# AdaLN layer with a quantized projection: results kept in y, an earlier first batch, h on four strips, fewer accumulating DMA pieces

## The chip, the cores and the metric

One Trainium2 chip, one of its cores. The metric is the device time of one execution in microseconds; the lower the better. Times come from three runs and from one profiled execution, whose span runs from the first to the last instruction.

## What is computed

x is (8, 1024, 512) in float32, cond (8, 512). For each batch a 512x512 layer is made out of cond and applied; then the result is quantized to fp8 steps with one scale over the whole tensor, and projected:

```python
ae = layernorm(cond, ln_g, ln_b)
h = gelu(ae @ w1 + b1)                       # exact gelu
xw = h @ w2 + b2                             # (8, 2*512*8)
x_a, x_b = split(xw); reshape to (b, 512, 8)
layer = base_layer + einsum('bdr,bkr->bdk', x_a, x_b)
y = x + einsum('btc,bco->bto', x, layer)
y_q, y_scale = quant_fp8(y)                  # scale from max|y| of the whole tensor
w_q, w_scale = quant_fp8(weight)
out = x + bf16(y_q @ w_q.T * (y_scale * w_scale) + bias)
```

The maximum over all of y means that no projection can begin before every y is made.

## The kernel before

Arrays lie features first: 128 partitions, KC = 4 chunks of 128 features, T = 1024 columns in two halves of N = 512. y (128 KB of each partition) holds all 8 batches; x is loaded into it and replaced by the result. Each engine runs its own program in its own order, tied to the others by semaphores; there is no planner.

**Opening.** Float32 products are made of fp32r halves: ScalarE (ACT) writes the high part (`layer_hi`, `part_hi`), VectorE (DVE) the rest (`layer_lo`, `part_lo`), and TensorE (PE) runs three products hi*hi, hi*lo, lo*hi. PE first keeps itself busy with 18 products of zeros (`keep_clock`), then makes batch 0 times the base layer (`by_passes` for half 0, L986; `x_base(0)` and `x_base(1)` for half 1, L997), and between them the conditioning: `condition` (L932) gives h in 8 rows, DVE turns it (`h_sum_t`), ACT applies gelu in 8 small steps, and nine loads of w2 (`w2_in`; 2 MB tiles 0 to 6, tile 7 in two halves) feed `w2_product` (L949), with b2 added by a product with a spreading matrix (L968). `spread` (L940) lays the factors out; `a_stack`, `b_stack`, `a_own` come of it; `u_half` and `correct` (L1004, L1018) repair batch 0, whose product ran with the base layer alone. The loads are issued by SyncE (SP) in a fixed order: cond, base, x of batch 0 (first half), w1, x (second half), the w2 tiles, x of batch 1, and so on.

**Main stage.** For batches 1 to 7, `x_layer` (L1092) is 96 matmuls a batch with `layer` (L1062) between. ACT and DVE split x and the layers, keep y and take maxima.

**Second stage.** After the global maximum (L684, L810 to L824) the steps t = 0 to 7 project batch 7, 0, 1, ... 6. ACT scales half of a y (`scale_y`, L509) and turns PE's result into bf16 (`finish_ffn`, L518); DVE rounds to fp8 steps (L839, L844, L849, three passes over bf16 patterns) and scales the other half (L828). A result piece (t, j) is 128 x 1024. There are two ways out: either x was copied to `out` earlier by DMA, and GpSimd (POOL) issues an accumulating DMA of the bf16 piece onto it (L379, the pieces in `BY_DMA`), or DVE adds x from a residual buffer (`add_x`, L860) and SP stores the float32 piece (L318). 24 pieces go the first way and 8 the second. Results of t >= 1 lie in a ring of three buffers, and from t = 4 ACT waits for the accumulating DMA that read the same buffer three steps ago.

Of the kernel before, what the change touches and what calls it, by code (L numbers as in the profile page):

```python
# [6 lines left out]
B, T, D = 8, 1024, 512  # L7
RANK = 8
P = 128
# [13 lines left out]
BY_DMA = {0: (0, 1), 1: (0, 1, 2, 3), 2: (0, 1, 2, 3), 3: (0, 1, 2, 3), 4: (0, 1, 2, 3), 5: (0, 1, 2, 3), 6: (0, 1)}  # L23
BANKS = (0, 4, 2, 6)
BUFFERS = 3
# [7 lines left out]
def adaln_ffn(nc, x, cond, base, w1, b1, w2, b2, ln_g, ln_b, w, bias, out):  # L33
# [5 lines left out]
    with ctx:  # L39
# [38 lines left out]
        with early:  # L78
# [3 lines left out]
            sb("under_layer_sum0", [P, KC, D // 2], f32, early)  # L82
# [3 lines left out]
            spread_b2 = sb("spread_b2", [RANK, COLS, QUAD // B, B], f32, early)  # L86
            spread_rows = sb("spread_rows", [P, STACKS * P], f32r, early)
# [6 lines left out]
            h_sum_t = sb("h_sum_t", [P, KC, QUAD], f32, early)  # L94
# [16 lines left out]
        a_turned = layer_lo[:, 0, :]  # L111
        u_hi, u_lo = ((layer_lo[:, 1 + n, :], u_second[:, n, :]) for n in range(2))

        late = ExitStack()
        with late:


            scaled = sb("scaled", [P, 2, T], f32, late)
            resid_two = sb("resid_two", [P, 2, T], f32, late)
            ffn_ring = sb("ffn", [P, BUFFERS, KC, T], bf16, late)  # L120
# [6 lines left out]
        ps_h = ps[0:QUAD, 5, :]  # L127
# [17 lines left out]
        resid_in = {t: sem(f"resid_in{t}") for t in (B - 2, B - 1)}  # L145
# [14 lines left out]
        h_sum = sem("h_sum")  # L160
        h_turned = sem("h_turned")
        h_ready = sem("h_ready")
# [53 lines left out]
        first_added_by_dma = sem("first_added_by_dma")  # L216
        added_by_dma = [[sem(f"added_by_dma{n}_{j}") for j in range(KC)] for n in range(BUFFERS)]
# [25 lines left out]
        def resid(t, j):  # L243

            return {0: y[:, LAST, j, :], B - 2: resid_two[:, j % 2, :], B - 1: resid_last[:, j, :]}[t]
# [11 lines left out]
        def _(sp):  # L257
            sp.dma_start(cond_sb, cond).then_inc(cond_in, 16)
            sp.dma_start(base_sb[:, :, :], base).then_inc(base_in, 16)
            sp.dma_start(y[:, 0, :, 0:N], x[0, :, :, 0:N]).then_inc(x_in[0], 16)  # L260
# [48 lines left out]
            for t in (0, B - 2, B - 1):  # L309
# [9 lines left out]

            sp.wait_ge(first_added_by_dma, 16 * len(BY_DMA[0]))  # L320
            for n in range(BUFFERS):
                for j in range(KC):
                    sp.wait_ge(added_by_dma[n][j], 16 * len([t for t in BY_DMA if t and t % BUFFERS == n and j in BY_DMA[t]]))
# [4 lines left out]
        def _(pool):  # L328
# [46 lines left out]
            for t, chunks in BY_DMA.items():  # L375
                for j in chunks:
# [3 lines left out]
                        .then_inc(added_by_dma[t % BUFFERS][j] if t else first_added_by_dma, 16)  # L380
# [3 lines left out]
        def _(act):  # L384
# [14 lines left out]
            def split_x_in_two(b, waits):  # L399

                for ready, count in waits:
                    act.wait_ge(ready, count)
                for kg, signal in enumerate((first_k_hi[b], x_hi)):
                    act.activation(part_hi[0][:, 2 * kg:2 * kg + 2, :], y[:, b, 2 * kg:2 * kg + 2, 0:N],
                                   ACT.Copy).then_inc(signal, 1)

            split_x_in_two(0, ((x_in[0], 16),))
# [3 lines left out]

            act.wait_ge(h_turned, 1)
            act.wait_ge(h_zero, 1)
            for k in range(KC):
                for g in range(GROUPS):
                    act.activation(h_cols[:, k, g, B * g:B * (g + 1)], h_sum_t[:, k, 0:B], ACT.Gelu,
# [68 lines left out]
            split_x_in_two(1, ((x_in[1], 16), (y_mm, 2), (u_mm, 1)))  # L485
            keep_u(1)
# [5 lines left out]
            act.activation(layer_hi[:, :, P:2 * P], layer_sum[0][:, :, P:2 * P], ACT.Copy).then_inc(layer_hi_ready, 1)  # L492
            split_layer(1, 1)
# [27 lines left out]
            def finish_half(t, j, h):  # L521

                act.wait_ge(ffn_mm, KC * t + j + h + 1)
                if h == 0:
                    act.wait_ge(added_by_dma[t % BUFFERS][j], 16 * ((t - 1) // BUFFERS))
# [3 lines left out]
            def second(t):  # L529
                for j in range(KC):  # L530
# [5 lines left out]
                    if j == (KC - 1 if t == 0 else 1) and t + 2 < B:  # L536
                        scale_y(t + 2, 0)
# [20 lines left out]
        def _(dve):  # L558
# [27 lines left out]
            for g in range(2):  # L586
                cols = slice(D // 2 * g, D // 2 * (g + 1))
                dve.wait_ge(layer_hi_ready, g + 1)
# [8 lines left out]
            split_x(0, 0)  # L597

# [5 lines left out]
            split_x(0, 1)  # L604

# [636 lines left out]
```

## Time and profile before

| | us |
|---|---|
| median of 3 runs (lowest, highest) | 307.42 (306.59, 308.2) |
| the profiled execution | 307.71 |
| its span | 305.7 |

Busy over the span: PE 280.2 us (92%), DVE 195.7 (64%), ACT 137.8 (45%), POOL 41.2 (13%). 69.42 MB were moved by DMA. The mean granted clock of TensorE was 0.977 of full speed. Busy shares mix three stages with different limits; the opening ends at about 73 us, the main stage at 228, and the last arithmetic at 294.2, which leaves more than 11 us to the end of the span in which only DMA works.

### The profile page before, as it was taken

What the parts mean: (1) busy time and instruction counts of PE and PEld (TensorE: products, weight loads), DVE (VectorE), ACT (ScalarE), POOL (GpSimd) and SP (SyncE); (2) the same over time, 40 slices, a digit from 0 to 9 for tenths busy, and PEclk for the clock granted to TensorE, in tenths of its full rate; (3) what the DMA queues carried; (4) which work ended last, traced back from release to release, by engine and by line L of the source; (5) the groups of instructions that cost most, each with busy time, mean ns of one, the idle gap of its engine ahead of it and who ended that gap; (6) DMA issues with size and microseconds to landing.
All of it is one profiled execution on the core that took longest, in us unless ns stands there. A gap on an engine that the chain in (4) does not pass through costs nothing.

```text
span 305.7 us, 3388 instructions
## 1 busy us (share of the span) xinstructions
PE 280.2 (92%) x1296; PEld 192.9 (63%) x1302; DVE 195.7 (64%) x209; ACT 137.8 (45%) x129; POOL 41.2 (13%) x47
## 2 busy tenths in 40 slices
PE   7699998999999999999999999999986989999920
PEld 2485453567887888888888888888862434444400
DVE  3735114288689597597297297288637989999540
ACT  3432002264326328326326326324008998989630
POOL 1360000000000000000000000000000447677100
PEclk9799999999999999999999999999999999999975
DMA  6999999991399000998994000000533299999997
GB/s 234 396 411 407 409 411 398 399 437 80 119 432 412 2 0 1 345 463 292 317 354 154 0 0 0 0 0 0 167 118 129 36 193 219 299 298 277 286 326 264
DMA packets 14347, 69.42 MB, mean 227 GB/s; under 512 B 1616, under 2 KB 1616, under 8 KB 12512
## 3 DMA queue, kind: packets, MB, share of 16 engines
q1 hardware_dynamic: 10288, 56.64, 48.9%
q0 software_dynamic: 3456, 12.58, 17.4%
q8 instruction: 8, 0.13, 0.2%
q10 hardware_dynamic: 592, 0.04, 0.1%
q14 instruction: 3, 0.02, 0.0%
HBM read 52.49 MB, written 29.36 MB: 268 GB/s over the span
## 4 chain that ended last, share of the span: by engine, by line
PE 81%; ACT 8%; DMA 3%; DVE 2%; issue 1%; SPq 0%; DVEq 0%
PE ps L1092 48%; PE ps L1141 13%; PE ps L986 6%; PE ps L949 4%; PE ps L997 4%; DMA y<-in_x 3%; ACT y L509 2%; PE ps L1062 2%; ACT scaled L518 1%; PE ps L932 1%; ACT ffn L518 1%; PE ps L1004 1%; ACT scaled L547 1%; DVE a_stack L757 1%; ACT scaled L549 1%
## 5 line engine op out<-in xcount | busy, mean ns | idle before, releaser
L1092 PE MATMUL ps<-part_hi,layer_hi 128*128 128x512 f32 x216 | 84.3, 390 | 0.1
L1092 PE MATMUL ps<-part_lo,layer_hi 128*128 128x512 f32 x216 | 84.1, 389 | 0.0
L1092 PE MATMUL ps<-part_hi,layer_lo 128*128 128x512 f32 x216 | 84.0, 389 | 0.0
L1141 PE MATMUL ps<-y_q,w_q 128*128 128x512 bf16 x244 | 54.0, 379 | 2.9 <-DVE y_q L849 1.5
L699 DVE TENSOR_REDUCE tile_max<-y (+1 forms) x28 | 33.8, 1214 | 29.1 <-ACT y L452 29.1
L1092 PEld LDWEIGHTS ps<-part_hi,layer_hi 128*128 128x128 f32 x216 | 40.6, 188 | 9.1 <-issue 0.8
L1092 PEld LDWEIGHTS ps<-part_hi,layer_lo 128*128 128x128 f32 x216 | 40.5, 188 | 8.5
L1092 PEld LDWEIGHTS ps<-part_lo,layer_hi 128*128 128x128 f32 x216 | 40.6, 188 | 8.0
L1141 PEld LDWEIGHTS ps<-y_q,w_q 128*128 128x128 bf16 x248 | 23.9, 98 | 33.0 <-issue 2.0
L594 DVE TENSOR_TENSOR part_lo<-y,part_hi 128x2048 fp32r<-128x2048 f32 x15 | 34.3, 2288 | 4.2 <-ACT part_hi L410 2.0
L442 ACT ACTIVATE part_hi<-y 128x2048 fp32r (+1 forms) x13 | 24.9, 1914 | 26.5 <-PE ps L1092 26.5
L459 ACT ACTIVATE layer_hi<-layer_sum 128x1024 fp32r<-128x1024 f32 x13 | 13.8, 1062 | 47.8 <-PE ps L1092 37.8
L518 ACT ACTIVATE ffn<-ps,bias_col,sc 128x1024 bf16<-128x1024 f32 x27 | 31.5, 1213 | 6.0 <-PE ps L1141 6.0
L379 POOL DMA_DIRECT2D out<-ffn x22 | 28.4, 1428 | 11.4 <-ACT ffn L518 11.3
L452 ACT ACTIVATE y<-ps 128x1024 f32 (+1 forms) x24 | 24.3, 1011 | 6.9 <-PE ps L1092 6.9
L674 DVE TENSOR_TENSOR layer_lo<-layer_sum,layer_hi 128x1024 fp32r<-128x1024 f32 x13 | 15.9, 1223 | 11.4 <-ACT layer_hi L459 11.4
L379 POOL DMA_DIRECT2D out<-scaled x2 | 3.5, 2015 | 139.8 <-ACT scaled L518 139.8
L610 DVE TENSOR_TENSOR y<-y,ps 128x1024 f32<-128x1024 f32 x8 | 9.5, 1216 | 17.6 <-PE ps L997 13.1
L839 DVE TENSOR_SCALAR y_q<-y 128x2048 int16<-128x2048 int16 x14 | 16.7, 1228 | 2.0 <-PE ps L1141 2.0
L661 DVE TENSOR_TENSOR layer_sum<-ps,base_sb 128x1024 f32<-128x1024 f32 x13 | 15.3, 1217 | 1.7 <-PE ps L1062 1.7
L509 ACT ACTIVATE y<-y,sc 128x2048 f32<-128x2048 f32 x8 | 16.0, 2024 | 0.0
L949 PE MATMUL ps<-y,h_cols 128*32 128x512 f32 x128 | 14.8, 596 | 0.0
(129 smaller groups left out, 246.0 us busy)
## 6 DMA issues: line engine op xcount, KB each, us to landing
y<-in_w SPq DMA_DIRECT2D x7, 2048.0 KB, 23.6
y<-in_x SPq DMA_DIRECT2D x6, 2048.0 KB, 10.7
out<-ffn POOLq DMA_DIRECT2D x22, 512.0 KB, 11.7
y<-in_x SPq DMA_DIRECT2D x4, 1024.0 KB, 13.0
y<-in_w SPq DMA_DIRECT2D x4, 1024.0 KB, 9.8
out<-in_x SPq DMA_DIRECT2D x2, 1024.0 KB, 25.7
resid_last<-in_x SPq DMA_DIRECT2D x1, 2048.0 KB, 7.8
out<-resid_last SPq DMA_DIRECT2D x3, 512.0 KB, 10.3
```

The lines of the kernel that those rows point to most:

```text
L379: pool.dma_start(out[t - 1 if t else LAST, :, j, :], ffn(t, j), accum_op=ALU.add)\
L442: act.activation(part_hi[h][:, :, :], y[:, b, :, N * h:N * (h + 1)], ACT.Copy).then_inc(x_hi, 1)
L452: act.activation(y[:, b, 2 * g:2 * g + 2, N * h:N * (h + 1)], ps[:, bank:bank + 2, :], ACT.Copy).then_inc(y_kept, 1)
L509: act.activation(y[:, t - 1, 2 * h:2 * h + 2, :], y[:, t - 1, 2 * h:2 * h + 2, :], ACT.Copy, scale=y_scale).then_inc(y_scaled, 1)
L518: act.activation(ffn(t, j), ps[:, BANKS[j]:BANKS[j] + 2, :].rearrange("p a n -> p (a n)"), ACT.Identity, bias=bias_col[:, j:j + 1], scale= ...
L594: dve.tensor_tensor(part_lo[h][:, :, :], y[:, b, :, N * h:N * (h + 1)], part_hi[h][:, :, :].bitcast(f32), ALU.subtract).then_inc(x_lo, 1)
L699: dve.tensor_reduce(tile_max[:, at:at + 1] if isinstance(b, int) else tile_max[:, bass.ds(at, 1)], src, AX.XY, ALU.max, apply_absolute_val ...
L839: dve.tensor_scalar(q_half(par, h).bitcast(i16), high_half(y[:, t - 1, 2 * h:2 * h + 2, :]), HALF_STEP, None, ALU.add).then_inc(q_rounded, 2)
L949: last = pe.matmul(ps[QUAD * j:QUAD * (j + 1), PRODUCT_BANK + side, :], h_cols[:, k, group, :], w2_tile(i)[:, j, kl, :], start=(group == 0 ...
L986: last = pe.matmul(ps[:, first_bank + c, :], w_part[:, k, P * c:P * (c + 1)], x_part[h][:, k, :], start=(n == 0 and k == 0), stop=(n == 2 ...
L1092: last = pe.matmul(ps[:, first_bank + c, :], w_part, x_part[h][:, k, :], start=(k == 0 and w_part is w_hi and x_part is part_hi), stop=(k ...
L1141: last = pe.matmul(ps[:, BANKS[j] + h, :], w_q[:, k, P * j:P * (j + 1)], y_q[par][:, k, N * h:N * (h + 1)], start=(k == 0), stop=(k == KC ...
```

## The change

1. **Results in y.** The ring and ACT's waits for it go. A bf16 piece of step t >= 1 is written into `y[:, t - 1, j // 2]`, whose content has been rounded by then. One semaphore `added_by_dma` counts all accumulating pieces.
2. **20 accumulating, 12 plain pieces.** `BY_DMA` loses pieces 2 and 3 of t = 5 and pieces 0 and 1 of t = 6. DVE adds those four at step 6, in front of those of t = 7. Their x is read earlier: `resid_two` (half of batch 4) and the new `resid_four` (batch 5) once the last layer is split, `resid_last` (batch 6) as before: 2.5 batches, all in the main stage.
3. **First x in two DMAs**, chunks 0 and 1 and then 2 and 3. ACT splits each when it has come. ACT makes only the left half of `layer_hi` from the base layer; DVE makes the right half.
4. **keep_clock** has 26 products in place of 18.
5. **h on four strips.** The four products of `condition` go to four strips of 32 partitions, each with its own start; ACT keeps them (`h_parts`); `turn_h`, four small matmuls with a 0/1 matrix `same_row`, sums and turns them between the two chunks of `x_base(0)`. DVE's turning of h goes. `same_row` costs DVE one small reduction.
6. **b2 as fp32r halves**, made by ACT (`b2_hi`) and DVE (`b2_lo`) and added at the head of each side, as two fp32r matmuls.
7. **Order.** `u_half(1, ...)`: chunks 0, 1 go ahead of `w2_product(7)`, chunks 2, 3 from between `layer_half(1, 4, 0)` and `correct(0)` to behind `w2_product(7)`. DVE sums the first layer columns of batch 1 ahead of splitting x of batch 1; ACT's `keep_u(1)` goes behind the first two `layer_hi` pieces. In the second stage ACT's `scale_y(2, 0)` goes ahead of the four `finish_ffn` of t = 0.

```diff
-BY_DMA = {0: (0, 1), 1: (0, 1, 2, 3), 2: (0, 1, 2, 3), 3: (0, 1, 2, 3), 4: (0, 1, 2, 3), 5: (0, 1, 2, 3), 6: (0, 1)}
+BY_DMA = {0: (0, 1), 1: (0, 1, 2, 3), 2: (0, 1, 2, 3), 3: (0, 1, 2, 3), 4: (0, 1, 2, 3), 5: (0, 1)}
...
         def ffn(t, j):
-            if t == 0:
-                return scaled[:, j // 2, T // 2 * (j % 2):T // 2 * (j % 2 + 1)].bitcast(bf16)
-            return ffn_ring[:, t % BUFFERS, j, :]
+            home = scaled[:, j // 2, :] if t == 0 else y[:, t - 1, j // 2, :]
+            return home[:, T // 2 * (j % 2):T // 2 * (j % 2 + 1)].bitcast(bf16)
...
-            sp.dma_start(y[:, 0, :, 0:N], x[0, :, :, 0:N]).then_inc(x_in[0], 16)
+            sp.dma_start(y[:, 0, 0:2, 0:N], x[0, :, 0:2, 0:N]).then_inc(first_x_in, 16)
+            sp.dma_start(y[:, 0, 2:4, 0:N], x[0, :, 2:4, 0:N]).then_inc(x_in[0], 16)
...
+            sp.wait_ge(layer_lo_ready, 2 * LAST + 2)
+            sp.dma_start(resid_two[:, :, :], x[B - 4, :, 2:4, :]).then_inc(resid_in[B - 3], 16)
+            sp.dma_start(resid_four[:, :, :], x[B - 3]).then_inc(resid_in[B - 2], 16)
+
             sp.wait_ge(y_mm, 4 * LAST + 2)
             sp.dma_start(resid_last[:, :, :], x[B - 2]).then_inc(resid_in[B - 1], 16)
-            sp.wait_ge(y_mm, 4 * B)
-            sp.dma_start(resid_two[:, :, :], x[B - 3, :, 2:4, :]).then_inc(resid_in[B - 2], 16)
...
-            for g in range(2):
-                cols = slice(D // 2 * g, D // 2 * (g + 1))
-                act.activation(layer_hi[:, :, cols], base_sb[:, :, cols], ACT.Copy).then_inc(layer_hi_ready, 1)
+            act.activation(layer_hi[:, :, 0:D // 2], base_sb[:, :, 0:D // 2], ACT.Copy).then_inc(layer_hi_ready, 2)
...
+            act.wait_ge(b2_in, 16)
+            act.activation(b2_hi, b2_sb, ACT.Copy).then_inc(b2_hi_ready, 1)
+            act.wait_ge(h_parts_mm, 1)
+            act.activation(h_parts[:, :], ps[:, H_BANK, :], ACT.Copy).then_inc(h_parts_kept, 1)
             act.wait_ge(h_turned, 1)
...
-            split_x_in_two(1, ((x_in[1], 16), (y_mm, 2), (u_mm, 1)))
-            keep_u(1)
+            split_x_in_two(1, ((x_in[1], 16), (y_mm, 2), (u_mm, 1)), ())
...
             act.activation(layer_hi[:, :, P:2 * P], layer_sum[0][:, :, P:2 * P], ACT.Copy).then_inc(layer_hi_ready, 1)
+            keep_u(1)
...
-                if t > BUFFERS:
-                    act.wait_ge(added_by_dma[t % BUFFERS][j], 16 * ((t - 1) // BUFFERS))
...
             def second(t):
+                if t == 0:
+                    scale_y(2, 0)
...
-                    if j == (KC - 1 if t == 0 else 1) and t + 2 < B:
+                    if t and j == 1 and t + 2 < B:
                         scale_y(t + 2, 0)
...
+            dve.wait_ge(base_in, 16)
+            dve.tensor_copy(layer_hi[:, :, D // 2:D], base_sb[:, :, D // 2:D]).then_inc(base_hi_by_dve, 1)
...
-            dve.wait_ge(h_sum, 1)
-            for q in range(COLS):
-                last = turn(h_sum_t, ps_h, q)
-            last.then_inc(h_turned, 1)
...
-                for after, j in ((2, 2), (3, 3)):
+                for after, added_t, j in ((2, 0, 2), (3, 0, 3), (B - 2, B - 3, 2), (B - 2, B - 3, 3)):
                     if t == after:
-                        add_x(0, j)
+                        add_x(added_t, j)
                 if t >= B - 2:
                     for j in range(KC):
-                        if j not in BY_DMA.get(t, ()):
-                            add_x(t, j)
+                        add_x(t, j)
...
                 for k in range(KC):
-                    last = pe.matmul(ps_h, ae_t[:, k, :], w1_sb[:, k, :], start=(k == 0), stop=(k == KC - 1))
-                last.then_inc(h_sum, 1)
+                    last = pe.matmul(ps[QUAD * k:QUAD * (k + 1), H_BANK, :], ae_t[:, k, :], w1_sb[:, k, :],
+                                     start=True, stop=True)
+                last.then_inc(h_parts_mm, 1)
+            def turn_h():
+                pe.wait_ge(h_parts_kept, 1)
+                pe.wait_ge(same_row_ready, 1)
+                for k in range(KC):
+                    last = pe.matmul(ps_h_t[:, k, :], h_parts[:, P * k:P * (k + 1)], same_row[:, :],
+                                     start=True, stop=True)
+                last.then_inc(h_turned, 1)
...
             w2_product(6)
             pe.wait_ge(turned, 1)
             u_half(0)
+            u_half(1, (0, 1))
             w2_product(7)
-            u_half(1, (0, 1))
+            u_half(1, (2, 3))
...
             layer_half(1, 4, 0)
-            u_half(1, (2, 3))
```

## Rows read from the trace of the kernel before

**Rows 1.** The page, busy time, share of the span and instructions.
```profile
PE 280.2 (92%) x1296; PEld 192.9 (63%) x1302; DVE 195.7 (64%) x209; ACT 137.8 (45%) x129; POOL 41.2 (13%) x47
```

**Rows 2.** The chain that ended last, in order of time: start, us, what.
```profile
10.62 12.78 PE ps L986 x48
23.40 3.55 PE ps L932 x8
26.95 5.66 PE ps L997 x24
32.61 3.57 PE ps L949 x32
36.18 1.05 PE ps L968 x2
...
58.11 1.85 PE ps L949 x16
...
72.82 5.70 PE ps L1092 x24
```

**Rows 3.** Timeline of ACT and DVE, opening: start, us, instruction, [idle before, releaser].
```profile
6.49 2.00 ACT L397 ACTIVATE layer_hi<-base_sb 128x1024 fp32r<-128x1024 f32 x2 [1.72 <-DMA base_sb<-in_base]
9.51 2.01 ACT L404 ACTIVATE part_hi<-y 128x1024 fp32r<-128x1024 f32 x2 [1.02 <-DMA y<-in_x]
...
11.55 2.29 DVE L594 TENSOR_TENSOR part_lo<-y,part_hi 128x2048 fp32r<-128x2048 f32 x1 [1.61 <-ACT part_hi L404]
...
28.42 0.28 DVE L749 CAST spread_rows<-y 128x256 fp32r<-128x256 f32 x1
```

**Rows 4.** Loads of w2 tile 6 and tile 7's second half: issue, us to landing.
```profile
L267 SPq DMA_DIRECT2D y<-in_w x1: 368/368/368, 36.2 to 36.2; - x1
DMA to landing us min/median/max: 15.5/15.5/15.5
...
L271 SPq DMA_DIRECT2D y<-in_w x1: 508/508/508, 45.2 to 45.2; - x1
DMA to landing us min/median/max: 12.2/12.2/12.2
```

**Rows 5.** Timeline around the factors and batch 1's first layer, PE and DVE.
```profile
53.06 1.16 PE L1045 MATMUL ps<-ident,a_own 128*128 128x128 f32 x8 [0.82 <-DVE a_own L652]
...
60.94 1.26 PE L940 MATMUL ps<-layer_hi,spread_rows 128*128 128x512 f32 x4
...
69.09 1.23 DVE L661 TENSOR_TENSOR layer_sum<-ps,base_sb 128x1024 f32<-128x1024 f32 x1 [0.21 <-PE ps L1062]
```

**Rows 6.** Stretches: length, PE, PEld, DVE, ACT, POOL busy, PEclk, DMA share, GB/s.
```profile
10.00:15.00 5.00, 4.38 (x12) 3.50 (x13) 3.16 (x5) 1.80 (x3) 2.04 (x5) 0.66 1.02 398
...
33.00:43.00 10.00, 10.00 (x62) 5.65 (x58) 0.94 (x1) 0.00 (x0) 0.00 (x0) 1.00 1.02 409
...
252.00:257.00 5.00, 4.95 (x24) 2.23 (x23) 5.00 (x7) 3.98 (x3) 4.53 (x4) 1.00 1.03 193
...
285.00:290.00 5.00, 5.00 (x25) 2.25 (x23) 3.56 (x3) 3.62 (x3) 0.00 (x0) 1.00 1.08 282
```

**Rows 7.** Timeline, start of the second stage.
```profile
243.42 2.06 ACT L509 ACTIVATE y<-y,sc 128x2048 f32<-128x2048 f32 x1
...
245.61 2.36 DVE L839 TENSOR_SCALAR y_q<-y 128x2048 int16<-128x2048 int16 x2 [1.29 <-PE ps L1141]
...
250.56 39.88 PE L1141 MATMUL ps<-y_q,w_q 128*128 128x512 bf16 x181 [1.52 <-DVE y_q L849]
```

**Rows 8.** Timeline of POOL and DVE in the second stage, and SP's waits after 290.
```profile
240.94 3.46 POOL L379 DMA_DIRECT2D out<-scaled  x2 [139.76 <-ACT scaled L518]
...
281.99 1.29 DVE L849 TENSOR_SCALAR y_q<-y_q 128x2048 bf16<-128x2048 bf16 x2
...
291.79 2.43 DVE L860 TENSOR_TENSOR resid_last<-resid_last,ffn 128x1024 f32<-128x1024 f32 x3 [0.50 <-ACT ffn L518]
...
SPq L323 <- DMA out<-ffn: 7.8, 1, 7.8
```

More of the change, by code:

```diff
@@ L144, in adaln_ffn @@
         copied = sem("copied")
-        resid_in = {t: sem(f"resid_in{t}") for t in (B - 2, B - 1)}
+        resid_in = {t: sem(f"resid_in{t}") for t in (B - 3, B - 2, B - 1)}
         consts = sem("consts")
@@ L159, in adaln_ffn @@
         ae_t_ready = sem("ae_t_ready")
-        h_sum = sem("h_sum")
+        h_parts_mm = sem("h_parts_mm")
+        h_parts_kept = sem("h_parts_kept")
         h_turned = sem("h_turned")
+        same_row_ready = sem("same_row_ready")
+        b2_hi_ready = sem("b2_hi_ready")
+        b2_lo_ready = sem("b2_lo_ready")
+        spread_b2_ready = sem("spread_b2_ready")
+        first_x_in = sem("first_x_in")
+        base_hi_by_dve = sem("base_hi_by_dve")
         h_ready = sem("h_ready")
@@ L215, in adaln_ffn @@
         ffn_ready = sem("ffn_ready")
-        first_added_by_dma = sem("first_added_by_dma")
-        added_by_dma = [[sem(f"added_by_dma{n}_{j}") for j in range(KC)] for n in range(BUFFERS)]
+        added_by_dma = sem("added_by_dma")
         added = sem("added")
@@ L318, in _ @@
                         sp.dma_start(out[t - 1 if t else LAST, :, j, cols], resid(t, j)[:, cols]).then_inc(stored, 16)
[L320 to L323, printed above, removed]
+            sp.wait_ge(added_by_dma, 16 * sum(len(chunks) for chunks in BY_DMA.values()))
             sp.wait_ge(stored, 16 * stores)
@@ L415, in _ @@
                 for g in range(GROUPS):
-                    act.activation(h_cols[:, k, g, B * g:B * (g + 1)], h_sum_t[:, k, 0:B], ACT.Gelu,
+                    act.activation(h_cols[:, k, g, B * g:B * (g + 1)], ps_h_t[:, k, :], ACT.Gelu,
                                    bias=b1_col[:, k:k + 1]).then_inc(h_ready, 1)
@@ L585, in _ @@
                 turn(ae_t, ae, q).then_inc(ae_turned, 1)
-            for g in range(2):
+            dve.wait_ge(base_in, 16)
+            dve.tensor_copy(layer_hi[:, :, D // 2:D], base_sb[:, :, D // 2:D]).then_inc(base_hi_by_dve, 1)
+            for g, (ready, made) in enumerate(((layer_hi_ready, 2), (base_hi_by_dve, 1))):
                 cols = slice(D // 2 * g, D // 2 * (g + 1))
-                dve.wait_ge(layer_hi_ready, g + 1)
+                dve.wait_ge(ready, made)
                 dve.tensor_tensor(layer_lo[:, :, cols], base_sb[:, :, cols], layer_hi[:, :, cols].bitcast(f32),
@@ L597, in _ @@
             split_x(0, 0)
+            dve.wait_ge(ident_there, 1)
+            dve.tensor_reduce(same_row[:, :], ident[:, :].rearrange("p (q n) -> p n q", n=QUAD)[:, 0:B, :],
+                              AX.X, ALU.add).then_inc(same_row_ready, 1)
+            dve.wait_ge(spread_steps, 2)
+            dve.tensor_copy(spread_b2_r[:, :], spread_b2[:, :, :, :].rearrange("p a g n -> p (a g n)"))\
+                .then_inc(spread_b2_ready, 1)
             dve.wait_ge(small_in, 16 * 4)
@@ L777, in _ @@
                                   base_sb[:, :, cols], ALU.add).then_inc(summed, 1)
+            dve.wait_ge(first_k_hi[1], 1)
+            dve.tensor_tensor(part_lo[0][:, 0:2, :], y[:, 1, 0:2, 0:N], part_hi[0][:, 0:2, :].bitcast(f32),
+                              ALU.subtract)
             dve.wait_ge(x_hi, 3)
@@ L949, in add_tile @@
                         last = pe.matmul(ps[QUAD * j:QUAD * (j + 1), PRODUCT_BANK + side, :], h_cols[:, k, group, :],
-                                         w2_tile(i)[:, j, kl, :], start=(group == 0 and k == 0),
+                                         w2_tile(i)[:, j, kl, :], start=False,
                                          stop=(group == GROUPS - 1 and k == KC - 1))
@@ L955, in w2_product @@
                 side = i // (TILES // SIDES)
+                if i % (TILES // SIDES) == 0:
+                    pe.wait_ge(spread_b2_ready, 1)
+                    pe.wait_ge(b2_lo_ready, 1)
+                    for b2_part in (b2_hi, b2_lo):
+                        pe.matmul(ps[:, PRODUCT_BANK + side, :], spread_b2_r[:, :], b2_part[:, side, :],
+                                  start=b2_part is b2_hi, stop=False)
                 pe.wait_ge(w2_in[i], 16)
@@ L963, in w2_product @@
                     add_tile(i, side, (1,))
-                if i % (TILES // SIDES) == 1:
-                    pe.wait_ge(b2_in, 16)
-                    pe.wait_ge(spread_steps, 2)
-                    pe.matmul(ps[:, PRODUCT_BANK + side, :], spread_b2[:, :, :, :].rearrange("p a g n -> p (a g n)"),
-                              b2_sb[:, side, :], start=False, stop=False)
             def by_passes(h, chunks, first_bank, waits, before_second=None):
@@ L989, in by_passes, with x_base @@
                 return last
-            def x_base(g):
+            def x_base(g, between=None):
                 for c in (2 * g, 2 * g + 1):
+                    if c == 2 * g + 1 and between:
+                        between()
                     for k in range(KC):
@@ L1027, in _ @@
             pe.wait_ge(y_kept, 1)
-            x_base(0)
+            x_base(0, turn_h)
             pe.wait_ge(h_ready, KC * GROUPS)
```

39 lines of the change are left out of this document (21 added, 18 removed).

## The prediction, made blind

> **What bounds the kernel now.** I read the page first: PE is busy 92% of the span [rows 1]. Then the chain of waits in order of time. From 10.62 us on almost every link is a PE link [rows 2], and in the main stage, from 72.82 to 228, the matmuls stand end to end; no edit touches that. What the change can move is the opening, up to the first `x_layer` at 72.82, and everything behind the maximum. Two more views were needed. The stretches show DMA at a share of 1.02 and 409 GB/s already in the opening [rows 6]: from about 5 us to 72 the loads run without a gap, so a w2 tile comes when DMA brings it, whatever PE does. And the stretches of the second stage show a DMA share of 1.08 at 285 to 290 [rows 6], while SP, after DVE's last add at 294.2, still waits 7.8 us for accumulating pieces [rows 8]. So the end of this kernel is set by DMA, not by PE, which finishes near 292.
>
> **Opening, up to the w2 tiles.** The first pass can start earlier for two reasons. ACT makes only half of `layer_hi` (1.0 us of the row of 2.00) and is free at 7.5. The base layer was there at 6.49 and the first megabyte of x at 9.51 [rows 3], 3.0 us apart, so half of that x is there at about 8.0. One split of 1.05 us gives 9.05, against 10.62 now. DVE's copy of the right half is a new operation: one element a cycle as in the cast of 256 in 0.28 us [rows 3] gives 1.1 us, from about 7 (the end of its turning of `ae`) to 8.0, so it is hidden; if it cost the double, PE would start about when it does now minus 1.5, so nothing. The second pass waits for `part_lo`, made in 2.29 us after the second half of x is split at 10.55: 12.9. Today the three passes take 12.78 us [rows 2]. 24 matmuls at the full clock go in 5.66 (L997, [rows 2]), so two passes of 16 take 7.6 and the first took about 5.1, up to 15.8, because the clock granted in 10 to 15 us is 0.66 [rows 6]: PE had stood idle before, from its last zero product near 7 to 10.62. The 8 more zero products at the full clock (about 0.22 each) fill this up to 8.7, so I count on the upper level, 2.4 GHz. The two further passes then end at 20.5 rather than 23.40, **-2.9**. `condition` costs 3.55 us for 8 instructions [rows 2]; on four strips it should go as `w2_product` does, where 32 instructions, that is 8 rounds of four strips, go in 3.57 us, so 2 rounds take 0.9: **-2.65**. The next product then waits some 0.35 for DVE to take the banks. `turn_h` is new: like the eight matmuls of L1045 (1.16 us for 128 columns, [rows 5]) as an upper end, and 0.5 as a lower one, since it has 8 columns but the same weights to load; I take 1.0 as its weights, not its columns, should bound it. ACT's keeping, 0.6, and the gelus, 1.64, lie beside the 2.8 us of a chunk of `x_base`. b2's two instructions cost 1.05 [rows 2], in fp32r two at 0.23: **-0.6**. Its halves are made by ACT at 16.6 to 17.6 and by DVE up to 20.2, where both stand idle. `x_base(1)` ends now at 36.18 + 1.05 + 5.66 = 42.9 [rows 2]; it would end at about 38.2: 4.7 us ahead.
>
> **What is left of it.** Tile 6 lands at 36.2 + 15.5 = 51.7, the second half of tile 7 at 45.2 + 12.2 = 57.4 [rows 4]. At 409 GB/s [rows 6] a tile of 2.1 MB takes 5.1, so tile 5 lands at 46.6 and tile 4 at 41.5. The loads already run gapless, so they come no earlier. PE, 4.7 ahead, reaches product 5 at 44.6 and waits 2.0; reaches product 6 near 49.6 and waits 2.1; then product 6 and three halves of `u_half` fill up to 56.6; product 7's second half waits for 57.4 and ends at 58.4. Today the product started at 58.11 and ended at 59.96 [rows 2]: 1.6 ahead is what the tiles leave of 4.7. Behind it, chunks 2 and 3 of `u_half` cover ACT's keeping of the product. Their 0.95 us is taken from in front of `correct(0)`; DVE sums the first columns before it splits x. By following each engine: spread from 59.4 (60.94 now, [rows 5]), first layer half at 61.25, `correct` done at 63.8, the passes to 70.3. But the second layer half of batch 1 goes sum on DVE (69.09 now, [rows 5]), high part on ACT, rest on DVE, and DVE, which now splits x and u and the first columns ahead of it, is free for it at 67.35; 3 x 1.2 us later `x_layer` starts at 70.95. Against 72.82: **the opening gives -1.9**. Bounds: -1.3 if the last 0.6 of the order gives nothing, -2.5 if that DVE chain is shorter than I think.
>
> **Second stage, PE.** PE idles 1.52 us before 250.56 for the rounding of t = 2, which began at 245.61, just when ACT's scaling of that half (243.42 + 2.06) was done [rows 7]. With the scaling ahead of the four finishes DVE can begin at 244.3, 1.3 earlier. What the moved 1.9 us delays is the finishes of t = 0: PE's t = 1 waits about 0.45 for its banks. So t = 2 starts at 249.5, **-1.0** for PE. The ring's waits ended nothing: each of ACT's idles there is 0.5 us and was ended by PE. Their removal costs and gives 0.
>
> **Second stage, DMA.** The end is DMA's, so PE's 1.0 gives nothing by itself. An accumulating piece alone on the DMA: 0.524 MB at 282 GB/s [rows 6] is 1.86 us. A plain store's price I take from loads of the same 4 KB rows: 0.524 MB at 409 GB/s [rows 6] is 1.28 us. Four pieces change sides: 4 x (1.86 - 1.28) = **-2.3**. Ends: 0 if a store costs as much as an accumulate, -2.3 the other. The x for them, 3 MB, is read at about 195 to 205 and 218, when DMA had nothing to do; the x that is copied to `out` for them is less. The other way goes the moved scaling: the two accumulating pieces of t = 0 are issued 1.9 later than 240.94 [rows 8]. At that stage DMA is not yet full of work, but slow: 193 GB/s at a share of 1.03 in 252 to 257 [rows 6], 2.7 us a piece, and from then on it never empties. So a part of the delay stays: from 0, if the first two pieces are out of the way before the third (issued at 246.9), to 1.9. The second of the two would land at about 251, when now the third is at work: +0.8. DVE has two more adds back to back: from 283.3 [rows 8] nine pieces at 1.13 and two halves, end 294.8, and 1.0 less for PE's shift: 293.8, against 294.2. At its first store, near 283.9, three accumulating pieces are still queued (5.6 us), and a store comes each 1.13 for 1.28 of DMA, so DMA stays full to its end. **Second stage: -2.3 + 0.8 = -1.5.**
>
> The page "SBUF — State Buffer" of the Trainium skill (section "SBUF: two separate sides") says that GpSimd can't write descriptors while DVE holds their common port. The row at 193 GB/s beside a DVE that is busy throughout agrees, and by this rule the opening of the stream stays slow, while the four pieces moved to SP are spared; in the sum above nothing changes.
>
> **Sum.** -1.9 - 1.5 = -3.4. The profiled execution took 307.71, 2.0 more than its span; so 304.3. Against the median of the runs, 307.42, it is 304.0.
>
> **Rivals.** (1) *The stream doesn't fall behind, or even follows PE.* If the first pieces' delay is absorbed, and the arrival of the others (1.0 earlier) counts, the second stage gives -2.3 to -3.4, the sum -4.2 to -5.3: about 302.5. For it: at 193 GB/s DMA may be waiting for issues rather than for itself. (2) *The stores save nothing.* Stores to memory may run at 1.86 us a piece, or the whole 1.9 of delay stays: -1.9 + 0 + 0.8, or -1.9 - 2.3 + 1.9: 305.1 to 306.3. Against it: the traffic of an accumulating piece includes reading what is there. (3) *The clock falls in the new waits.* PE stands idle for 2.0 and 2.1 us before products 5 and 6. Rows 6 show 0.66 after some 3.5 us without work; no row shows what 2 us does. The first pass's 16 matmuls took 5.1 us rather than 3.6: 1.5 for one such spell, of which 0.9 is hidden in the wait for 57.4. So +0.6 to +2.1: 304.6 to 306.1. The Trainium skill's page "TensorE: Matmul & The Clock Gate" (Part 1: The HAM clock gate) says that the low clock is the default and only activity lifts it; this speaks for the rival, and the idle ahead of 10.62 agrees. (4) *Slower.* The same mechanism, lasting: from product 5 at 46.6 each us at 1.2 GHz loses half a us of PE work. The 3.4 of gain and the 0.9 of cover are gone when the clock is low for 8.6 us, and 1.5 us of loss is reached from 12 us, for example 46.6 to 59: 309. Against it: PE has work in most of this stretch. (5) *The opening doesn't do what it says*: if four strips with a start each run one behind the other, 2.65 us are lost out of the 4.7, still ahead by 2.05 at product 5: the tiles hide it, and the result is the forecast's.
>
> **How the numbers follow.** Forecast 304.0, chance 0.50 (with 5); (1) 302.5, 0.22; (2) 305.1 to 306.3, 0.13; (3) 304.6 to 306.1, 0.10; (4) 309, 0.05. About 0.5% of 307.4, 1.5 us, is what a measurement can tell from no change. Faster by more than that (under 305.9): the forecast, (1), and the larger part of (2) and (3), less something for terms that miss together: 0.84. Within: 0.11. Slower: 0.05. The range leaves out 0.1 on each side: 301.9, in case (1), to 306.3, the upper end of (2).
>
> **What would show it.** Right: first pass at about 9.1 and a clock of 1.00 in 10 to 15; L932 in about 0.9 us; `x_base(1)` done near 38; waits of about 2 us before the products of tiles 5 and 6; `x_layer` from about 71. In the second stage no idle of PE before t = 2, a DMA share over 1.05 until 3 us before the end, SP's last long wait for stores, not for accumulating pieces. Wrong: a clock under 1 in 45 to 60; `x_layer` starting before 70 or after 72; the time from PE's last matmul to the end of the span not about a us shorter than today's 13.6 (the second stage as a whole loses 1.5, PE's part of it 1.0).

## The result, and the profile after

The changed kernel takes 303.26 us in the median of four runs (302.71 to 304.98), the kernel before beside it 307.81 (306.59 to 308.93). The ratio is 0.9886, 95% interval 0.9851 to 0.9921. Beside the first set of experiments it was measured again: 302.83 (302.67 to 303.28), ratio 0.9844, interval 0.979 to 0.9898. Forecast were 304.0 and a range of 301.9 to 306.3. The profiled execution, shown below, took 304.98, with a span of 303.0; it is the slowest of the four, and one of the rivals turns out to have a part in that.

The page after, busy time, clock and DMA in 40 slices, and the two DMA queues (q0 is GpSimd's, the accumulating pieces); it answers to [rows 1].

```profile
PE 281.6 (93%) x1318; PEld 193.2 (64%) x1318; DVE 200.7 (66%) x213; ACT 137.9 (46%) x130; POOL 34.6 (11%) x43
...
PEclk9999999899999999999999999999999999999995
DMA  7999999992299000799880000003950079999997
...
q1 hardware_dynamic: 10976, 58.74, 50.5%
q0 software_dynamic: 2880, 10.49, 14.4%
```

One slice of the opening, 53 to 61 us, shows a clock under full. The chain that ended last, in order of time (start, us, what), against [rows 2]:

```profile
1.61 8.54 PE ps L935 x26
10.15 10.92 PE ps L1011 x48
...
22.53 2.97 PE ps L1024 x12
25.50 0.79 PE ps L955 x8
26.29 2.88 PE ps L1024 x12
29.17 0.66 PE ps L985 x2
29.83 3.61 PE ps L973 x32
33.46 18.20 DMA y<-in_w
...
51.70 3.54 PE ps L973 x16
55.24 2.97 PE ps L1031 x12
58.20 1.85 PE ps L973 x16
...
72.71 5.68 PE ps L1121 x24
```

The three passes go in 10.92 us, not 12.78; the waiting link in front of 51.70 is now the load of w2 tile 6; the product behind it takes 3.54 us, where the same 16 instructions take 1.85 at 58.20. And `x_layer` starts at 72.71, against 72.82 before. In this execution the opening gave almost nothing. Stretches of the same kernel (columns as in [rows 6]) show why, and how the end looks:

```profile
45.00:50.00 5.00, 3.22 (x24) 1.09 (x20) 2.93 (x3) 1.02 (x1) 0.00 (x0) 1.00 1.02 403
50.00:55.00 5.00, 4.46 (x24) 1.57 (x24) 0.00 (x0) 0.60 (x1) 0.00 (x0) 0.66 1.05 388
...
280.00:285.00 5.00, 5.00 (x25) 2.27 (x24) 5.00 (x7) 3.43 (x4) 0.00 (x0) 1.00 1.09 278
285.00:290.00 5.00, 5.00 (x25) 2.25 (x23) 5.00 (x6) 3.43 (x4) 0.00 (x0) 1.00 1.06 331
290.00:295.00 5.00, 0.87 (x5) 0.20 (x2) 3.35 (x4) 1.72 (x3) 0.00 (x0) 0.89 1.03 419
295.00:300.00 5.00, 0.00 (x0) 0.00 (x0) 0.00 (x0) 0.00 (x0) 0.00 (x0) 0.50 1.02 413
```

PE is busy for only 3.22 us of 45 to 50, and in the next 5 us the granted clock is 0.66 of full speed. At the end DMA stays at a share of 1.02 or more up to 300, but it moves 413 to 419 GB/s once only plain stores are left, against 278 with accumulating pieces alone (280 to 285; from 285 to 290 both kinds are under way). SP's wait at the end is now for the stores, no more for the accumulating pieces of [rows 8]:

```profile
SPq L333 <- DMA out<-resid_last: 8.8, 1, 8.8
```

In the second stage, against [rows 7]:

```profile
242.21 46.94 PE L1169 MATMUL ps<-y_q,w_q 128*128 128x512 bf16 x216 [0.20 <-ACT scaled L527]
...
243.97 2.43 DVE L853 TENSOR_SCALAR y_q<-y 128x2048 int16<-128x2048 int16 x2
```

The rounding of t = 2 starts at 243.97, 16.15 us after the last maximum and not 17.66, PE's gap of 1.52 us is gone, and one of 0.20 stands at t = 1 instead.

Two marks divide every profile: the start of the first `x_layer`, and the last maximum on y (the start of DVE's last `tile_max` reduction). Between them nothing changed: 155.1 to 155.2 us in each. What follows is told by them. Each row is one profile, and the last column of the eight profiles with 20 accumulating pieces, the moved scaling and nothing else new behind the maximum spreads from 74.2 to 75.2, so less than 1 us between two rows proves little.

| kernel | first x_layer | last maximum | span | from the maximum to the end |
|---|---|---|---|---|
| before | 72.82 | 227.95 | 305.7 | 77.8 |
| changed, first profile | 72.71 | 227.82 | 303.0 | 75.2 |
| changed, again | 71.63 | 226.81 | 301.3 | 74.5 |
| opening only | 71.20 | 226.37 | 303.7 | 77.3 |
| second stage only | 72.93 | 228.12 | 302.7 | 74.6 |
| waits filled | 71.33 | 226.44 | 300.9 | 74.5 |
| scale_y back | 71.09 | 226.26 | 300.6 | 74.3 |
| 24 pieces accumulate | 70.87 | 226.01 | 303.7 | 77.7 |
| 18 pieces accumulate | 71.00 | 226.14 | 298.9 | 72.8 |
| 18 zero products | 72.84 | 228.02 | 302.2 | 74.2 |
| a longer wait, empty | 75.61 | 230.77 | 305.9 | 75.1 |
| a longer wait, filled | 74.01 | 229.21 | 304.3 | 75.1 |
| filled, a quarter of tiles 6 and 7 | 70.86 | 225.99 | 300.2 | 74.2 |
| filled, 18 pieces | 70.86 | 225.99 | 298.8 | 72.8 |

### The profile page after: what moved, and what is told of

The parts are those of the page before. It is cut to its first block, busy times and chain, and to the rows that moved or that the text cites. A ratio compares the mean times of both kernels' runs of the same rounds, so it can differ in the third digit from the quotient of the medians.

```text
span 303.0 us, 3414 instructions
## 1 busy us (share of the span) xinstructions
PE 281.6 (93%) x1318; PEld 193.2 (64%) x1318; DVE 200.7 (66%) x213; ACT 137.9 (46%) x130; POOL 34.6 (11%) x43
## 4 chain that ended last, share of the span: by engine, by line
PE 76%; DMA 6%; DVE 6%; ACT 4%; issue 3%; DVEq 0%; POOL 0%; ACTq 0%; POOLq 0%
PE ps L1121 49%; PE ps L1169 12%; DMA y<-in_w 6%; PE ps L1011 4%; PE ps L973 3%; PE ps L935 3%; PE ps L1091 2%; PE ps L1024 2%; ACT y L521 2%; PE ps L1031 1%; DVE resid_four L874 1%; ACT scaled L556 1%; ACT scaled L558 1%; PE ps L1045 1%; DVE resid_two L874 1%
## 5 line engine op out<-in xcount | busy, mean ns | idle before, releaser
L527 ACT ACTIVATE y<-ps,bias_col,sc 128x1024 bf16<-128x1024 f32 x27 | 31.4, 1213 | 4.9 <-PE ps L1169 4.9
L388 POOL DMA_DIRECT2D out<-y x18 | 22.5, 1389 | 8.5 <-ACT y L527 8.4
L388 POOL DMA_DIRECT2D out<-scaled x2 | 2.6, 1311 | 141.7 <-ACT scaled L527 141.6
L973 PE MATMUL ps<-y,h_cols 128*32 128x512 f32 x128 | 16.6, 651 | 0.8 <-DMA y<-in_w 0.8
```

What stands on the lines that cost most here:

```text
L388: pool.dma_start(out[t - 1 if t else LAST, :, j, :], ffn(t, j), accum_op=ALU.add)\
L527: act.activation(ffn(t, j), ps[:, BANKS[j]:BANKS[j] + 2, :].rearrange("p a n -> p (a n)"), ACT.Identity, bias=bias_col[:, j:j + 1], scale= ...
L973: last = pe.matmul(ps[QUAD * j:QUAD * (j + 1), PRODUCT_BANK + side, :], h_cols[:, k, group, :], w2_tile(i)[:, j, kl, :], start=False, stop ...
```

## The experiments

**The changed kernel again, and its two halves.** No edit in the first; the others take the diff's hunks of one half each.

> The changed kernel once more, as the measure for the runs beside it. In its first profile x_layer started at 72.7 us, as before the change, because the granted clock was 0.5 of full speed from 51.6 to 55.0, just behind a stretch in which TensorE stood idle 2.3 us. Theory (the clock falls in the new waits, by chance of the execution): the time of single executions spreads over about 2 us, and where the clock stays at 1.00 in 45 to 60 the first x_layer starts near 71. Rival (the w2 loads bound the opening whatever the clock does): x_layer at 72.5 to 73 in every profile. Ratio to the kernel before 0.985 to 0.990.

Measured: ratio 0.9844 (0.979 to 0.9898); `x_layer` at 71.63. The clock did not fall here, and the product of tile 6 takes 1.92 us:

```profile
49.54 1.16 PE L1073 MATMUL ps<-ident,a_own 128*128 128x128 f32 x8 [0.47 <-DVE a_own L666]
52.24 1.92 PE L973 MATMUL ps<-y,h_cols 128*32 128x512 f32 x16 [1.55 <-DMA y<-in_w]
...
71.63 0.47 PE L1121 MATMUL ps<-part_hi,layer_hi 128*128 128x512 f32 x1 [0.37 <-DVE layer_lo L688]
```

The rival, 72.5 or later in every profile, falls. (`ident,a_own` is the turning of `a_own`; L973 behind it is w2's product 6.)

> The kernel before with the opening's part of the change alone (points 3 to 6 and the opening's part of 7); the second stage as before. Theory: -0.1 us when the clock falls near 51 us, -1.9 when it doesn't: ratio 0.994 to 1.000, x_layer starting at 72.7 or at 71. Rival (the opening is worth its 4.7 us at product 2 in full): ratio 0.985.

Measured: 306.05 us, ratio 0.9969 (0.9942 to 0.9997), `x_layer` at 71.20. That is a gain of 1.6 us in this profile and of 1.3 in the medians (307.35 - 306.05), inside the theory's 0.994 to 1.000; the rival's 0.985 is out. The 4.3 us by which product 2 is ahead are not worth 4.3 at the end.

> The kernel before with the second stage's part alone (results in y, 20 accumulating and 12 plain pieces, x of 2.5 batches read early, scale_y(2, 0) ahead of the finishes). Theory: the time from the maximum to the end falls by 2.3 to 2.6 us, ratio 0.991 to 0.993. Rival (the gain followed TensorE's shift as well): 3.4 us, ratio 0.989.

Measured: 303.54 us, ratio 0.9865 (0.981 to 0.9919). In the profile the second stage takes 74.6 instead of 77.8: 3.2 less, more than the theory's 2.3 to 2.6 and near the rival's 3.4. The medians fell by 3.8 us, and the ratio lies under both expectations (0.991 to 0.993, and 0.989). So this alone does not say whether TensorE's shift had a part in it; `scale_y` back and the numbers of pieces, below, bear on that. The medians of the two halves add up to 5.1 us, and the whole gave 4.5 beside them; with intervals of 0.3 to 0.6% to each side the difference says nothing.

**Filling the waits.**

```diff
             w2_product(5)
+            keep_clock(6, 1, spread_rows[:, 0:P], part_hi[0][:, 0, :])
...
             last.then_inc(turn_mm, 1)
+            keep_clock(2, 1, spread_rows[:, 0:P], part_hi[0][:, 0, :])
             w2_product(6)
```

> The changed kernel with eight matmuls of no use into a free bank in TensorE's waits, six ahead of the wait for a_own and two ahead of product 6. Theory (the low clock behind those waits ate the gain): granted clock 1.00 in 50 to 55, product 6 in 1.9 us rather than 3.5, first x_layer at about 71.0 rather than 72.7, and a ratio 0.003 to 0.006 under the changed kernel's. Rival (the w2 tiles bound it): x_layer stays at 72.5 or more, same time.

Measured: 302.52 us (302.4 to 303.01), ratio 0.9834 (0.9781 to 0.9888), 0.001 under the changed kernel's, so less than the 0.003 to 0.006 expected, and no difference that these intervals can tell. The clock was 1.00 in 50 to 55, `x_layer` came at 71.33. That is what the changed kernel has by itself when its clock holds (71.63). The fillers don't quicken such an execution; they could only spare the ones in which it falls. Nor is that shown for these short waits: the clock held in all three profiles with these fillers (this one, the quarter of the tiles, and both together), but with falls in two of seven unfilled ones, three in a row would hold by chance in about one case of three (5/7 to the third). One profile of a kernel can't show the cause, so the wait was made long enough to decide it.

**A longer wait, empty and filled.** The first adds the wait alone, the second 18 fillers in front of it:

```diff
             last.then_inc(turn_mm, 1)
+            keep_clock(18, 1, spread_rows[:, 0:P], part_hi[0][:, 0, :])
+            pe.wait_ge(w2_in[TILES - 1], 16)
             w2_product(6)
```

> The changed kernel in which product 6 also waits for the first half of tile 7, so that TensorE stands idle from about 50.7 to 54.7 us. Theory (idle time makes the granted clock fall): it falls in this profile, near 52 to 56, and the 16 instructions of product 6 or what follows take nearly twice their 1.9 us. Rival (the falls seen at 51.6 and 52.2 were chance and nothing to do with the wait): clock 1.00 from 15 to 228.

> The same longer wait, with 18 matmuls of no use (into a free bank) in front of it, which fill it up to about 54.8. Theory: the clock stays at 1.00 from 15 to 228, and the first x_layer starts 1 to 2 us earlier than in the run with the empty wait. Rival: no difference between the two.

Measured, one run each: the empty wait 307.97 us, the filled one 306.36. The empty one's timeline of PE:

```profile
54.55 3.60 PE L973 MATMUL ps<-y,h_cols 128*32 128x512 f32 x16 [3.56 <-DMA y<-in_w]
```

and the filled one's:

```profile
50.31 4.36 PE L935 MATMUL ps<-part_hi,spread_rows 128*128 128x512 f32 x18
54.60 1.92 PE L973 MATMUL ps<-y,h_cols 128*32 128x512 f32 x16
```

The same instructions start at the same time and take 3.60 or 1.92 us; the last maximum comes at 230.77 or 229.21. The stretches give the clock, 55 to 60 us, for the empty wait and then for the filled one:

```profile
55.00:60.00 5.00, 5.00 (x24) 2.00 (x17) 0.00 (x0) 0.00 (x0) 0.00 (x0) 0.70 1.05 388
```

```profile
55.00:60.00 5.00, 5.00 (x36) 2.70 (x32) 0.74 (x2) 0.60 (x1) 0.00 (x0) 1.00 1.05 387
```

Both theories' points hold, though the fall came at 54.6, when PE set to work again, and not at 52. The rival, that the falls had nothing to do with the wait, is hard to keep, but one pair alone could be chance. The first pass of the opening adds to it: behind 3.42 us without work (before) its 16 instructions took 5.53 us, behind 2.59 (second stage only) 5.30, behind 1.83 (18 zero products) 3.94, and with 26 zero products, where no such wait stands before it, 3.95 to 4.12. Apart from that place, the waits around 50 us and the tiny steps behind the maximum, the clock does not fall in any profile before the last matmul. The price of the fall in this pair is 1.6 us. The Trainium skill's page "TensorE: Matmul & The Clock Gate" (Part 1: The HAM clock gate) has the low clock as the default that activity lifts; these two runs agree.

**What w2's tiles take.** The filled kernel, with a quarter of tiles 6 and 7 loaded:

```diff
-                sp.dma_start(w2_tile(i), w2_source(w2, i)).then_inc(w2_in[i], 16)
+                rows = slice(0, 1) if i == 6 else slice(0, COLS)
+                sp.dma_start(w2_tile(i)[:, rows], w2_source(w2, i)[:, rows]).then_inc(w2_in[i], 16)
...
-                sp.dma_start(w2_tile(TILES - 1)[:, :, k, :], w2_source(w2, TILES - 1)[:, :, k, :])\
+                sp.dma_start(w2_tile(TILES - 1)[:, 0:1, k, :], w2_source(w2, TILES - 1)[:, 0:1, k, :])\
```

> The kernel with the filled waits, and of w2 tile 6 and of both halves of tile 7 only a quarter is loaded (the rest of those products uses what lay there, so a part of the layers is computed from other weights). Theory (the landing of tile 6 holds TensorE back after the turning of a_own): product 6 starts right behind it at about 51.2 instead of 51.95, and the first x_layer at about 70.5 instead of 71.3; the rest of the 4.7 us gained by product 2 stays lost, since a_own comes no earlier. Rival (the tiles alone took the gain): product 5 on follow at once and x_layer starts at 69 or before.

Measured, one run: 302.24 us. PE's timeline, with DVE's row that makes `a_own`:

```profile
49.18 0.49 DVE L667 TENSOR_SCALAR a_own<-a_stack,rank_mask 128x512 fp32r<-128x512 f32 x1
...
50.06 1.05 PE L1075 MATMUL ps<-ident,a_own 128*128 128x128 f32 x8
50.87 0.70 PE L936 MATMUL ps<-part_hi,spread_rows 128*128 128x512 f32 x2
51.50 1.92 PE L974 MATMUL ps<-y,h_cols 128*32 128x512 f32 x16
```

No wait for tiles 6 and 7 is left (product 5 still waits 0.71 for its own, fully loaded), and product 6 still starts only at 51.50, `x_layer` at 70.86; two runs with all of the tiles had 70.87 and 70.86. The rival, 69 or before, falls. The theory is half right: product 6 does follow the turning of `a_own`, but 0.3 later than I wrote, because the fillers themselves stand in the way. `a_own` was made by 49.67, and the turning starts at 50.06, when the six before it are nearly through; then come the two. So the run doesn't show how much earlier it could start without them. The waits for tile 6 in the seven profiles with the changed opening, no fillers and the waits as they come are between 0.51 and 1.55 us; the rest of the lost lead lies elsewhere (below, in the part on the opening).

**18 zero products.** `keep_clock(26, ...)` becomes `keep_clock(18, ...)` again.

> The changed kernel with 18 products of zeros at the start as before, not 26. TensorE then stands idle for some 2 us before the first pass. Theory (the w2 tiles absorb whatever the front gains or loses up to 2 us): even where the granted clock falls in the first pass, and that pass takes 5.1 us rather than 3.6, the first x_layer starts where it did, at 71.2 to 71.7; ratio as the changed kernel's. Rival (every us of the front counts): 1.5 us later, ratio 0.004 higher.

Measured: 302.95 us, ratio 0.9873 (0.9831 to 0.9915). PE's timeline:

```profile
8.87 3.94 PE L1011 MATMUL ps<-part_hi,layer_hi 128*128 128x512 f32 x16 [1.83 <-ACT part_hi L411]
...
46.59 1.92 PE L973 MATMUL ps<-y,h_cols 128*32 128x512 f32 x16 [0.82 <-DMA y<-in_w]
49.51 1.16 PE L1073 MATMUL ps<-ident,a_own 128*128 128x128 f32 x8 [0.99 <-DVE a_own L666]
51.83 3.32 PE L973 MATMUL ps<-y,h_cols 128*32 128x512 f32 x16 [1.16 <-DMA y<-in_w]
...
72.84 0.47 PE L1121 MATMUL ps<-part_hi,layer_hi 128*128 128x512 f32 x1 [0.37 <-DVE layer_lo L688]
```

The clock did not fall in the first pass, in spite of 1.83 us without work before it, so the case that the run was made for did not come up. The pass even started at 8.87, earlier than in the changed kernel's first profile (9.79 by its timeline; the chain above counts it from the end of the zero products, 10.15), where the 26 products ran at 1.2 GHz until 7.2 us. With 26 products it starts between 8.75 and 9.79. And the clock fell at tile 6 instead, as in that profile: 3.32 us, and `x_layer` at 72.84. The theory and its rival asked what a slow first pass costs further on, and that stays open, as does whether the eight further zero products are worth anything.

**scale_y(2, 0) back** behind the finishes of t = 0:

```diff
             def second(t):
-                if t == 0:
-                    scale_y(2, 0)
...
-                    if t and j == 1 and t + 2 < B:
+                    if j == (KC - 1 if t == 0 else 1) and t + 2 < B:
```

> The changed kernel with scale_y(2, 0) back behind the four finishes of t = 0; all else as changed. TensorE's projection of t = 2 then begins some 1.1 us later again. Theory (the end is set by DMA, which never empties from about 250 us on): the time from the last maximum on y to the end of the span stays at 74.5 to 75.1 us, ratio equal to the changed kernel's within 0.001. Rival (the second stage follows TensorE): 75.6 to 76.1, ratio 0.0035 higher.

Measured: 302.95 us, ratio 0.9868 (0.9829 to 0.9907). From the maximum to the end 74.3 us: the theory's side, the rival's 75.6 does not come. DVE's last add ends at 292.95, 66.7 after the maximum, where the changed kernel's first profile has 293.34, 65.5 after it. GpSimd's first accumulating piece goes out 13.0 us after the maximum, not 14.9. So the run changes two things at once, arithmetic that ends 1.2 us later and a stream that starts 1.9 earlier, and both together change nothing beyond the spread. That the later arithmetic costs nothing is borne out by SP, which still waits 6.9 us for stores behind the last add. The ratio doesn't decide: the theory had it within 0.001 of the changed kernel's, which was 0.9844 and 0.9886 in its two measurements. And the rounding of t = 2 starts 17.66 us after the maximum again, as before, so it was ACT's scaling that it waited for, as the prediction says, though [rows 7] names PE there.

**Numbers of accumulating pieces.** 24 as before (results still in y, no ring), and 18, for which the other half of batch 4's x is read into the free place in front of `resid_two`:

```diff
-BY_DMA = {..., 5: (0, 1)}
+BY_DMA = {..., 5: (0, 1, 2, 3), 6: (0, 1)}
...
```

```diff
-BY_DMA = {..., 5: (0, 1)}
+BY_DMA = {..., 4: (0, 1, 2, 3)}
...
+            sp.wait_ge(y_mm, 4 * B)
+            sp.dma_start(resid_two[:, 0:2, :], x[B - 4, :, 0:2, :]).then_inc(resid_in[B - 3], 16)
...
```

> The changed kernel with 24 accumulating and 8 plain pieces as before (pieces 2, 3 of t = 5 and 0, 1 of t = 6 accumulate again), results still in y, no ring. Theory (each piece that accumulates costs DMA 1.88 us instead of 1.25): 4 x 0.63 = 2.5 us later, the second stage takes 77.0 to 77.4 us, ratio 0.008 higher than the changed kernel's. Rival (the ring's waits or the place of the results matter): less than 1 us of it comes back.

Measured: 305.89 us, ratio 0.9956 (0.9917 to 0.9995), second stage 77.7 us, against 74.2 to 75.2 in the profiles with 20. That is all of the second stage's gain (the two profiles of the old second stage have 77.8 and 77.3), and 0.3 to 0.7 more than the theory's 77.0 to 77.4. The rival, the ring or the place of the results, is out. SP's last wait in it:

```profile
SPq L333 <- DMA out<-resid_last: 11.8, 1, 11.8
```

> The changed kernel with 18 accumulating and 14 plain pieces: all of t = 5 is added by DVE too, the missing half of its x is read once TensorE is through with the last layer. Theory (DMA sets the end): 2 x 0.63 = 1.3 us less, second stage 73.2 to 73.8 us, ratio 0.004 lower. Rival (VectorE becomes the bound): its adds end 2.3 us later, at about 295.6 of the first profile's clock, and DMA runs dry between stores; no gain.

Measured: 302.59 us (300.89 to 303.75), ratio 0.9849 (0.9799 to 0.9899); the times spread too far for the ratio to tell. The profile's second stage takes 72.8 us, 1.4 to 2.4 less than with 20, and somewhat under the theory's 73.2 to 73.8. DVE's adds and SP's last wait in it:

```profile
289.24 4.69 DVE L876 TENSOR_TENSOR resid_last<-resid_last,y 128x1024 f32<-128x1024 f32 x5
```

```profile
SPq L335 <- DMA out<-resid_last: 2.7, 1, 2.7
```

The adds end at 293.93, 67.8 after the maximum, 2.3 later than with 20 as the rival says, but SP's wait behind them has shrunk from 8.8 to 2.7 us: the two ends now nearly meet, and a further piece would probably find VectorE in its way; no run tried it.

**Both together**: the fillers and 18 pieces.

> The filled waits and 18 accumulating, 14 plain pieces together. Theory (the two gains add): first x_layer at 71.3 or before, 72.8 us from the last maximum to the end, median about 1.5 to 2.0 us under the changed kernel's 302.8 to 303.3, ratio 0.977 to 0.981 to the kernel before. Rival (stores come after one another at VectorE's pace): no better than the filled kernel's 0.983.

Measured: 301.25 us in six runs (300.84 to 301.56), ratio 0.981 (0.9785 to 0.9834), `x_layer` at 70.86 and 72.8 us from the maximum to the end. That is 5.9 us under the kernel before beside it (307.16), and some 1.6 to 2.0 under the changed one's medians, which come from other sets of runs; its slowest run, 301.56, is faster than the fastest of the changed kernel's eight, 302.67.

## Why the prediction was right, point by point

**The bound.** Right. In the second stage DMA sets the end: arithmetic that ended 1.2 us later (scale_y back) or 2.3 us later (18 pieces) cost nothing that shows, while two or four pieces moved to the other path changed it by 1.4 us or more.

**The second stage, -1.5, was -2.6 to -3.6.** Two terms of its sum were mis-sized. The pieces were put at 4 x (1.86 - 1.28) = 2.3. Taking them back alone cost 2.5 to 3.5 us (77.7 against 74.2 to 75.2), so some 0.8 a piece. From the stretches above, the rates give 0.524 MB at 278 GB/s, 1.89 us, less 0.524 at 413, 1.27: 0.62 a piece, 2.5 in all. What the rest is, was not taken apart. And of the +0.8 for accumulating pieces of t = 0 that start later nothing was seen: without the delay the stage takes 74.3, with it 74.2 to 75.2. That spread is wider than the term. With 24 pieces it is 77.7 with the delay and 77.8 and 77.3 without. So the runs don't tell the delay's price from nothing. PE's own shift, -1.0, was -1.2 by the end of its last matmul (64.22 us after the maximum before, 63.05 after), and gave nothing by itself, as written. Why the accumulating stream starts slowly (239 GB/s in 250 to 255, 278 later) no run took apart; DVE is busy throughout in the fast stretch of 280 to 285 too, but GpSimd issues nothing there.

**The opening, -1.9, was -1.2 to -2.0 with the clock held, and nothing where it fell.** The terms were close: the first pass at 8.75 to 9.79 rather than 9.1 (the zero products are not done at 8.7 as the step says: by the traces' records the granted clock rises between 4.3 and 7.2 us from one execution to another; the views by stretch count the time before the first record as full); `condition` 1.06 us for 0.9; `turn_h` 0.79 for 1.0; b2 0.66 for 0.46. DVE's copy took 0.70 for 1.1. Product 2 starts 3.8 to 4.4 us ahead, for 4.7. Then, as written, the lead shrinks: in the profile of the second measurement 3.5 at the turning of `a_own` (49.54 for 53.06; 0.66 of this loss is b2's second pair, which now stands ahead of `spread` at 42.09 and stood behind product 5 at 51.11 before), 1.9 at product 6 behind the wait for its tile (52.24 for 54.15), 1.8 at `correct(0)` (62.44 for 64.28), and 1.2 at `x_layer`, where DVE's part of the second layer half is the last link.

Two things the step had wrong. Tile 7 is not a wait of PE's: its weight loads wait for the tile by 0.42 to 0.47 us in seven profiles, but the 16 matmuls take 1.92 or 1.93 as elsewhere, and with three quarters of tiles 6 and 7 unloaded nothing came earlier than in the luckiest runs with them. And the wait for `a_own`, 0.47 to 1.52 us, is missing in it: the idleness stood in three pieces (0.29 to 1.35 before product 5, this one, 0.51 to 1.55 before product 6), not in two of 2 us.

**Rival (3), the falling clock, chance 0.10,** is what happened in the first profile and in that of the 18 zero products, two of seven profiles that have these waits unfilled. Its price was put at 0.6 to 2.1 us and is 1.1 to 1.8 (72.71 for 71.63 or 70.87), and 1.6 in the pair of longer waits. It was wrong to give it a chance as one case of the whole kernel: it is a property of an execution, so the median carries only a part of it.

**Rival (1)**, 302.5, is as near to the first median, 303.26, as the forecast (0.76 and 0.74 us away), and nearer to the second, 302.83, for half of its reason: the stream seems not to fall behind, but it does not follow PE. **Rival (2)** is out: a plain store runs as fast as the loads of the opening, 413 to 419 GB/s. **Rival (4)** did not happen: in the two short-wait profiles the low clock lasted from 51.6 to 55.0 and from 52.2 to 55.6, and it was at 1.00 again behind that. **Rival (5)** is out: `condition` took 1.06 us where it took 3.55, so the four strips run side by side.

**The signs named beforehand.** Two signs of being wrong stood in the first profile: a clock under 1 in 45 to 60 (0.66 in 50 to 55), and `x_layer` after 72 (72.71). By them the prediction was wrong on the opening of that execution; in five of the seven profiles neither is there. The third was not seen: from PE's last matmul to the end it is 12.1 us, 1.4 shorter. Among the signs of being right, the DMA share of over 1.05 up to 3 us before the end did not come; it was 1.03 and 1.02 there, with DMA still full.

**The sum.** The medians fell by 4.5 us, for 3.4. The second stage gave over a us more than forecast (1.1 to 2.1), the opening from as much as forecast (70.87 for 70.95) to 1.9 less. So where the two misses fall together, as in the first profile (a span shorter by 2.7), they cancel in part, and that is luck. Where the clock holds, the second stage's mis-sized terms remain, and the forecast is about a us too cautious. The bound and the direction of both halves were right for the reasons given; the size was right only within the range.

## What to carry to other kernels

Where DMA works on behind the last arithmetic, count the pieces of each path by what they cost the DMA engines: an accumulating one took 1.9 us where a plain store took 1.3, and arithmetic to spare is well spent on plain ones until its own end meets DMA's. An opening that runs ahead of gapless loads gives only what the last tiles and the chains beside and behind them leave. And a step made faster in front of a wait makes that wait longer: look at the granted clock in the stretch behind it, over several profiles, and where it falls, try to fill the wait with matmuls of no use, few enough to be done when it ends (here they held up the turning of `a_own` by some 0.3 us).

## What the hardware showed that I had not expected

The clock fell in two of seven profiles with about 2 us of idleness in two pieces before product 6 (1.52 and 0.51 us before the fall at 51.6, 0.99 and 1.16 before the one at 52.2), and held in the five others with nearly the same waits, so one profile does not tell whether a kernel has this loss. The same idleness, 2.00 to 2.05 us, stands in those five. A fall in the chain of tiny steps behind the maximum (at 230.3 us in the filled kernel, at 228.5 in the last one) cost nothing that shows: 74.5 and 72.8 us, as in the others of their kind. A third one, at 229.5 with 24 accumulating pieces, has no twin to compare with. A cast of 128 x 1024 from SBUF to SBUF by DVE took 0.70 us, less than the 1.1 that the cast of 128 x 256 in [rows 3] leads to.
